# 32-row attention scores in pairs of heads, with the masked key stack placed by DMA

**Profile.** How to read it: one execution, slowest core, us unless ns; L and a number is a source line. 1 busy time by engine, 2 the same in 40 slices (tenths; PEclk the granted TensorE clock), 3 DMA queues, 4 the chain that set the end, 5 groups by cost and what they waited for, 6 DMA issues and landing times.

```text
span 1242.7 us, 25307 instructions
## 1 busy us (share of the span) xinstructions
PE 1045.0 (84%) x6717; PEld 739.9 (60%) x6718; DVE 740.6 (60%) x1659; ACT 770.0 (62%) x1787; POOL 507.3 (41%) x922
## 2 busy tenths in 40 slices
PE   4648889999999999999997899999925683799990
PEld 3524445555555555555543788888823463799990
DVE  7757567666676776666763544434458891455545
ACT  3425767788787877887875455555536450566653
POOL 2038773333323323332324033333331477366663
PEclk9879999999999999999998999999976797899995
DMA  9941110000000000000012311111161111455526
GB/s 200 174 61 43 36 39 4 2 0 0 0 0 0 0 0 0 0 0 0 1 34 103 99 48 44 43 47 43 32 190 36 54 52 52 125 141 140 141 75 203
DMA packets 77048, 70.18 MB, mean 56 GB/s; under 512 B 8428, under 2 KB 63480, under 8 KB 76982
## 3 DMA queue, kind: packets, MB, share of 16 engines
q1 hardware_dynamic: 67462, 52.09, 17.8%
q0 software_dynamic: 8864, 16.94, 4.1%
q10 hardware_dynamic: 656, 0.34, 0.1%
HBM read 40.40 MB, written 30.31 MB: 57 GB/s over the span
## 4 chain that ended last, share of the span: by engine, by line
PE 66%; POOL 11%; ACT 6%; DMA 5%; issue 5%; DVE 4%; SPq 2%; ACTq 0%; POOLq 0%
PE psum L1473 11%; PE psum L1454 10%; PE psum L1414 10%; POOL sorted_rows L1596 8%; PE psum L1358 6%; PE psum L1315 5%; PE psum L1230 3%; PE psum L1437 3%; DMA bias_rows<-bias_p 3%; PE psum L1232 3%; PE psum L1231 3%; ACT pT L1139 2%; PE psum L1304 2%; ACT kz L1107 2%; PE psum L1417 2%
## 5 line engine op out<-in xcount | busy, mean ns | idle before, releaser
L810 DVE TENSOR_REDUCE mpart<-psum 128x4 f32<-128x512 f32 x576 | 364.0, 686 | 181.7 <-PE psum L1417 104.2
L1139 ACT ACTIVATE pT<-psum 128x512 f32<-128x512 f32 (+3 forms) x768 | 338.5, 500 | 132.4 <-PE psum L1473 125.2
L1473 PE MATMUL psum<-qm,kz 128*128 128x512 f32 (+2 forms) x768 | 289.5, 406 | 9.6 <-ACT pT L1139 8.6
L1680 POOL TENSOR_SCALAR_AFFINE_SELECT pT<-pT 128x128 f32<-128x128 f32 x512 | 150.3, 304 | 338.8 <-ACT pT L1139 333.3
L1414 PE MATMUL psum<-kz,qs 128*128 128x512 f32 x576 | 236.3, 425 | 20.0 <-ACT qs L1110 17.3
L1473 PEld LDWEIGHTS psum<-qm,kz 128*128 128x128 f32 x768 | 140.4, 191 | 75.9 <-ACT pT L1139 58.2
L1454 PE MATMUL psum<-pT,Vs 128*32 128x512 f32 (+3 forms) x1536 | 164.5, 500 | 16.6 <-POOL pT L1680 16.5
L1414 PEld LDWEIGHTS psum<-kz,qs 128*128 128x128 f32 x576 | 107.8, 189 | 116.7 <-DVE mpart L810 80.3
L1596 POOL DMA_INDIRECT sorted_rows<-rows,slot_i x128 | 126.2, 986 | 81.8 <-issue 36.2
L1618 POOL DMA_INDIRECT expert_rows<-yo,destf x71 | 68.9, 970 | 159.4 <-ACT yo L1012 154.2
L1628 POOL DMA_INDIRECT expert_rows<-pyo,destf x78 | 92.8, 1189 | 62.3 <-DVE pyo L734 47.7
(11 more groups left out here) (218 smaller groups left out, 1774.1 us busy)
## 6 DMA issues: line engine op xcount, KB each, us to landing
praw<-in_w SPq DMA_DIRECT2D x39, 256.0 KB
yback<-expert_rows SPq DMA_DIRECT2D x16, 512.0 KB, 7.4
sorted_rows<-pad_rows SPq DMA_DIRECT2D x1, 5070.0 KB, 59.2
px<-sorted_rows SPq DMA_DIRECT2D x39, 130.0 KB, 3.1
sorted_rows<-pad_rows SPq DMA_DIRECT2D x1, 4615.0 KB, 29.9
xg<-sorted_rows SPq DMA_DIRECT2D x71, 65.0 KB, 1.8
wst<-in_W SPq DMA_DIRECT2D x4, 1024.0 KB, 6.6
xres<-in_x SPq DMA_DIRECT2D x4, 512.0 KB, 8.5
```

Source lines behind the costliest of these rows:

```text
L810: nc.vector.reduce_max(mpart[:, :, i, jt], psum[:, bank, :].rearrange("p (j k) -> p j k", j=HPG), AX).then_inc(sem("ring_vec"), 1)
L1139: nc.scalar.activation(pT[:, (g % 4) * HPG + j, 0:width], psum[:, bank, skip:skip + width], ACT.Exp, scale=HD ** -0.5).then_inc(sem("exp_d ...
L1473: nc.tensor.matmul(psum[:, 4 + (NB * n + u) % SCORES, 0:width + skip], kz[n % 2][:, j, jt * P:(jt + 1) * P], qm[n % 2][:, q0 - skip:q0 + w ...
L1680: nc.gpsimd.affine_select(out=blk, in_=blk, compare_op=ALU.is_ge, fill=0.0, base=0, pattern=[[1, P]], channel_multiplier=-1).then_inc(sem( ...
```

**Starting point.**

| | before |
|---|---|
| time, median of 3 (lowest to highest) | 1235.68 us (1235.36 to 1235.91) |
| profiled execution: its own time, its span | 1244.88 us, 1242.7 us |
| busy in the whole span: PE, DVE, ACT, POOL | 84%, 60%, 62%, 41% |
| busy in 290:530 us: PE, PEld, DVE, ACT, POOL | 237.1, 135.7, 165.1, 191.3, 79.0 us of 240 |
| granted TensorE clock in 290:530 us | 1.00 |
| DMA traffic in 290:530 us | 0 GB/s |

**Reference program.**

```python
q, k, v = (split_heads(lora_linear(xn, w_, a_, b_)) for ...)        # (4, 16, 1024, 8)
scores = jnp.einsum('bhqd,bhkd->bhqk', q, k) / jnp.sqrt(8.)
scores = jnp.where(jnp.tril(ones((S, S))), scores, -jnp.inf)
ctx = jnp.einsum('bhqk,bhkd->bhqd', softmax(scores), v)
x = x + lora_linear(merge_heads(ctx), wo, ao, bo) + moe_ffn(xn)     # 8 experts, top 2
...                                                                 # layer 2: gated scan and another moe_ffn
```

**Modification.** The "k" units no longer write four masked planes from ScalarE. Both halves of iteration n + 2's key stack are transposed late in iteration n, ScalarE copies each once to a staging tile `kst`, and the sync engine sends four DMAs a half, each moving one head's 32 partitions into its plane of `kz`; only the first two iterations' stacks are still written by ScalarE, zeros included. A score reads 32 partitions of `kz` and `qm` in place of 128. Scores are issued two at a time, for heads in neighbouring row groups and into different banks; the value products and the ring's products follow a pair. The scores have four PSUM banks in place of three, the ring three in place of four. The loop's turn holds six iterations (two turns) in place of two (six turns).

```diff
+        kst = [at(f"kst{i}", Z + 159744 + 2048 * i, [CHUNK], F32R) for i in range(2)]
...
-        RING, SCORES, OUT = 4, 3, 7
+        RING, SCORES, OUT = 3, 4, 7
...
-                if u == 6 and nxt:
-                    units.append((u, ("k", 1)))
...
                     units.append((u, ("k", 0)))
                 if u in (36, 38) and nxt2:
                     units.append((u, ("q", (u - 36) // 2)))
-                if u in (41, 44) and nxt:
+                if u == 40 and nxt2:
+                    units.append((u, ("k", 1)))
+                if u in (42, 44) and nxt:
                     units.append((u, ("m", int(u == 44))))
...
-            with eng.Fori(0, NIT - 5, 2) as turn:
-                body(2, turn)
-                body(3, turn)
+            with eng.Fori(0, NIT - 9, 6) as turn:
+                for n in range(2, 8):
+                    body(n, turn)
...
+            def key_stacks(n, turn):
+                if n < 0 or n + 2 >= NIT:
+                    return
+                for half in range(2):
+                    wait(sp, "ring_sca", upto(n, ("k", half)), PER_SCA, turn)
...
+                    wait(sp, "b_full", NB * n + (32 if half == 0 else NB), NB, turn)
...
+                    for j in range(HPG):
+                        r = slice(32 * j, 32 * j + 32)
+                        sp.dma_start(kz[n % 2][r, j, half * CHUNK:(half + 1) * CHUNK].bitcast(F32),
+                                     kst[half][r, :].bitcast(F32)).then_inc(sem(f"kz_in{half}"), 16)
...
-                if kind == "k":
-                    m = n + 2 if half == 0 else n + 1
-
-                    if m >= 2:
-                        wait(a, "b_full", NB * (m - 2) + (32 if half == 0 else NB), NB, turn)
+                if kind == "k" and n < 0:
                     for j in range(HPG):
-                        last = nc.scalar.activation(kz[m % 2][:, j, r], psum[:, bank, :], ACT.Copy,
+                        last = nc.scalar.activation(kz[n % 2][:, j, r], psum[:, bank, :], ACT.Copy,
                                                     scale=cst[:, C_HEAD + j:C_HEAD + j + 1])
+                elif kind == "k":
+                    if n >= 1:
+                        wait(a, f"kz_in{half}", 64 * n, 64, turn)
+                    last = nc.scalar.copy(kst[half][:], psum[:, bank, :])
...
                     if (i, jt) == (0, 0):
-                        count = upto(m - 2, ("q", 1)) if m - 2 >= -1 else len(FRONT)
+                        count = upto(m - 2, ("k", 1)) if m - 2 >= -1 else len(FRONT)
                         wait(pe, "ring_sca", count, PER_SCA, turn)
-                    if (i, jt) == (TPB // 2, TPB // 2):
-                        wait(pe, "ring_sca", upto(n, ("k", 1)), PER_SCA, turn)
+                        if m >= 2:
+                            wait(pe, "kz_in0", 64 * (m - 1), 64, turn)
+                    if (i, jt) == (TPB // 2, TPB // 2) and m >= 2:
+                        wait(pe, "kz_in1", 64 * (m - 1), 64, turn)
...
-                for u in range(NB):
+                def scores(u):
+                    g, j = divmod(u, HPG)
+                    if u == 0:
+                        wait(pe, "ring_sca", upto(n - 1, ("m", 1)), PER_SCA, turn)
+                    if not (n == 0 and u < SCORES):
+                        wait(pe, "exp_done", NB * n + u + 1 - SCORES, NB, turn)
+                    r = slice(32 * j, 32 * j + 32)
+                    jt = GROUPED[g][1]
+                    q0, width, skip = b_columns(g)
+                    nc.tensor.matmul(psum[:, RING + (NB * n + u) % SCORES, 0:width + skip],
+                                     kz[n % 2][r, j, jt * P:(jt + 1) * P],
+                                     qm[n % 2][r, q0 - skip:q0 + width],
+                                     start=True, stop=True).then_inc(sem("b_full"), 1)
+
+                for u in range(0, NB, 2):
                     if n >= 0:
-                        g, j = divmod(u, HPG)
...
-                        nc.tensor.matmul(psum[:, 4 + (NB * n + u) % SCORES, 0:width + skip],
-                                         kz[n % 2][:, j, jt * P:(jt + 1) * P],
-                                         qm[n % 2][:, q0 - skip:q0 + width],
-                                         start=True, stop=True).then_inc(sem("b_full"), 1)
-                    if u == 1 and n >= 1:
+                        scores(u)
+                        scores(u + 1)
+                    if u == 0 and n >= 1:
                         pv(n - 1, turn, NGROUPED - 1)
-                    if n >= 0 and u % HPG == HPG - 1 and u > HPG:
+                    if n >= 0 and u % HPG == 2 and u > HPG:
                         pv(n, turn, u // HPG - 1)
-                    for w in fills.get(u, ()):
+                    for w in fills.get(u, []) + fills.get(u + 1, []):
                         ring_fill_signal(n, turn, w, cn)
```

More of the change, by code:

```diff
@@ L310, in program @@
         by_vector = ("A", "o")
-        FRONT = [(0, ("k", 0)), (0, ("q", 0)), (0, ("q", 1))]
+        FRONT = [(0, ("k", 0)), (0, ("k", 1)), (0, ("q", 0)), (0, ("q", 1))]
         BACK = [(0, ("o", 1))]
@@ L348, in program @@
         PER_SCA = PER_ALL - PER_VEC
-        assert 2 * PER_ALL % RING == 0 and NB % SCORES == 0 and NGROUPED % 4 == 0
+        assert 6 * PER_ALL % RING == 0 and NB % SCORES == 0 and NGROUPED % 4 == 0
         assert len(ring_units(1)) == PER_ALL and len(ring_units(NIT - 3)) == PER_ALL
@@ L484, in _ @@
             sp.dma_start(bz[0:3, :], bias_rows).then_inc(sem("bz_in"), 16)
+            def key_stacks(n, turn):
[3 more added lines that the diff above has]
+                    wait(sp, "ring_sca", upto(n, ("k", half)), PER_SCA, turn)
+                    if turn is not None:
+                        sp.sem_inc(sem("sync_waited"), 1)
+                    wait(sp, "b_full", NB * n + (32 if half == 0 else NB), NB, turn)
+                    if turn is not None:
+                        sp.sem_inc(sem("sync_waited"), 1)
+                    for j in range(HPG):
+                        r = slice(32 * j, 32 * j + 32)
+                        sp.dma_start(kz[n % 2][r, j, half * CHUNK:(half + 1) * CHUNK].bitcast(F32),
+                                     kst[half][r, :].bitcast(F32)).then_inc(sem(f"kz_in{half}"), 16)
+            attention_iterations(sp, key_stacks)
             sp.wait_ge(sem("ring_full"), all_upto(NIT - 2, ("m", 1)))
@@ L1137, in body @@
                         _, width, skip = b_columns(g)
-                        bank = 4 + (NB * n + u) % SCORES
+                        bank = RING + (NB * n + u) % SCORES
                         nc.scalar.activation(pT[:, (g % 4) * HPG + j, 0:width], psum[:, bank, skip:skip + width],
@@ L1425, in ring_fill @@
                 elif w[0] == "k":
-                    m = n + 2 if half == 0 else n + 1
-                    wait(pe, "tok_ready", m + 1, 1, turn)
-                    src = tk[m % 2][:].rearrange("p x r -> p (x r)")
+                    wait(pe, "tok_ready", n + 3, 1, turn)
+                    src = tk[n % 2][:].rearrange("p x r -> p (x r)")
                 elif w[0] == "q":
@@ L1463, in body @@
                     fills.setdefault(u, []).append(w)
-                for u in range(NB):
-                    if n >= 0:
-                        g, j = divmod(u, HPG)
[L1467 to L1472, removed]
-                        nc.tensor.matmul(psum[:, 4 + (NB * n + u) % SCORES, 0:width + skip],
-                                         kz[n % 2][:, j, jt * P:(jt + 1) * P],
-                                         qm[n % 2][:, q0 - skip:q0 + width],
-                                         start=True, stop=True).then_inc(sem("b_full"), 1)
-                    if u == 1 and n >= 1:
+                def scores(u):
[12 more added lines that the diff above has]
+                for u in range(0, NB, 2):
+                    if n >= 0:
+                        scores(u)
+                        scores(u + 1)
+                    if u == 0 and n >= 1:
                         pv(n - 1, turn, NGROUPED - 1)
-                    if n >= 0 and u % HPG == HPG - 1 and u > HPG:
+                    if n >= 0 and u % HPG == 2 and u > HPG:
                         pv(n, turn, u // HPG - 1)
-                    for w in fills.get(u, ()):
+                    for w in fills.get(u, []) + fills.get(u + 1, []):
                         ring_fill_signal(n, turn, w, cn)
```

**Predicted.** TensorE was taken to set the pace in the attention loop. Per iteration 1.1 (TensorE) + 1.0 (ScalarE waits) - 0.4 (ring) = 1.7 us, over 15 iterations 25 us: 1210 us, range 1172 to 1246 us.

**Outcome.** The kernel now needs 6.0% more time.

The changed kernel takes 1309.42 us (median of 4, 1303.83 to 1314.64) against 1235.77 us before on the same chip: ratio 1.0596, 95% interval 1.0552 to 1.0640, slower by 73.7 us. The profiled execution took 1308.69 us with a span of 1306.6 us.

A forecast was written before the change was run, and what follows sets the result against it.

The forecast's parts named there:

- changes of tiling: TensorE, attention loop: leaving 128x128 tiling for score pairs adds one and a half round trips, about 0.34 us a group.
- save a start of 0.23 us: Attention loop scores: two 32-row scores in different row groups run together; four full-width scores save two starts, 0.46 us.
- the strongest way for the forecast to fail: Scores of a pair do not overlap: 2.5 us an iteration lost, 1273 us; slower was given 0.23.
- a round trip: TensorE leaving 128x128 tiling and coming back, read around the value product: some 0.24 us.
- all nine groups: TensorE's gain of some 0.12 us a group was counted in nine groups an iteration.
- The gain of 1.1 us an iteration: TensorE in the attention loop: starts saved less tiling changes paid, over nine groups, 1.1 us an iteration won.
- ScalarE's relief and the fourth score bank: Score weights wait 3.3 us an iteration for ScalarE; fewer copies and a fourth bank take back 1 us.
- the ring's three banks: Maxima products wait for VectorE; three banks in their ring give back perhaps 0.4 us an iteration.
- The key DMAs stayed off the path: Key DMAs start several microseconds ahead of their readers and so add no time.

**Why the prediction was wrong.**

The time forecast was 1210 us, in a range of 1172 to 1246, and 1309 was measured. The main cause of the measured outcome is twofold, and each half costs about as much as the other: issuing the scores in pairs, with value products and ring units behind a pair (35 us), and the 32-row form of the scores, with the changes of tiling and the longer spells at half clock that came with it (33 us). A chain of kernels gives the sizes (ratios to the kernel before, times 1236 us). "Whole planes" are scores that read all 128 partitions; an iteration's "tail" is the time from VectorE's reduction of its maxima to its next ring reduction, the "stage" the rest:

| step | ratio | the step alone |
|---|---|---|
| kernel before | 1 | |
| six iterations a loop turn, nothing else | 1.0070 | +8.7 us |
| and key DMAs, the new places of the "k" and "m" units, 3 ring and 4 score banks; whole planes, one score at a time | 1.0044 | -3.2 us |
| and scores in pairs, with what follows them behind the pair | 1.0327 | +35.0 us |
| and 32 rows of each plane (the changed kernel) | 1.0596 | +33.2 us |

The kernels did not all run on the same chip, each beside the kernel before. By the intervals of the ratios a step is uncertain by 2 to 3 us for the first three and by about 6 us for the last, so the two large steps can't be told apart in size, and the step of -3.2 us is hardly clear of nothing.

Point by point:

- That the two scores of a pair run together and save a start of 0.23 us was right. Both records of a full-width pair lie within 0.50 us, and what follows starts 0.43 us behind the pair's start. That they would not overlap was named as the strongest way for the forecast to fail; it is not what happened, and its 1273 us lie below the 1309 measured.
- The changes of tiling were priced at 0.34 us a group of four scores. That they cost time was right, the size was not, and this is the first step that failed. The price of a round trip, 0.24 us, was read from the value products and ended at the start of the first product behind one; that product then takes 0.34 us to the next start in place of 0.23. A 32-row pair costs 0.09 us to enter, 0.20 us to leave, and 0.10 us on the first product behind it. A group therefore adds 0.09 + 0.20 + 0.10 for its first pair and 0.09 for its second, and 0.11 where that pair goes straight to the value product (0.20 in place of 0.09): 0.59 us against 0.46 won. From one value product to the next, with four ring products, a mask product and four full-width scores between, it is 3.28 us before, 3.28 us in pairs of whole planes and 3.41 us with 32-row pairs: 0.13 us lost. The sum also took all nine groups as full-width, but 24 full-width scores are six groups. Narrower scores have a shorter start to save: the group with 256-column scores took 2.50 us with 32 rows and 2.14 us with whole planes. The gain of 1.1 us an iteration became a loss of 1.1 us (stage 29.2 us with whole planes, 30.3 us with 32 rows). The Trainium skill, TensorEngine Tiling (Array Packing), Key Properties, says that changing the mode, not just the tile, drains the engine; the trace agrees in that the added time lies at the changes of tiling, 0.09 us ahead of a pair and 0.20 and 0.10 us behind it.
- The order in pairs had no price at all in the sum. That is the step that was left out, and it cost 2.4 us an iteration: with whole planes the iteration is 37.7 us in pairs and 35.3 us one at a time. Most of it lies in the tail between the iterations (8.4 against 6.4 us), a chain from the maxima through TensorE's transposes, ScalarE's `qm` copies and the next first score to the first new maximum. In pairs, the transposes that carry the first maxima stand behind a score that waits for a bank and behind a value product (2.24 us behind the transposes of the key unit in place of 0.68 us), so the first `qm` copy came 4.6 us behind the maxima in place of 3.3 us; and the first ring product stands behind two scores and a value product, 1.11 us in place of 0.33 us. More of TensorE's work stands in the tail, where VectorE has no ring unit to reduce: 62 matmuls in pairs, busy for 7.83 of 8.43 us, and 52 one at a time, busy for 6.38 of 6.38 us. The stage has fewer in return (164 against 172) but did not get shorter (29.2 and 28.9 us). With 32-row scores four at a time it was worse: a tail of 11.4 to 13.5 us and 1.126 of the time before.
- That the clock stays at full speed was not written but assumed. After the stall at the loop's turn the granted clock was 0.50 from 443 to 453 us with 32-row pairs; with whole planes it was 0.50 over 423:428 us and 0.91 over the next 5 us. Early in the loop it was 0.50 from 155 to 180 us with 32 rows, behind a wait of 2.4 us for GpSimd's masked block; with whole planes, behind a wait of 2.1 us, it was 0.50 over 150:155 us and 0.92 over the next 5 us. Over 120:130 us it was 0.55 with 32 rows and 1.00 with whole planes. From the distances of the maxima, each with 1.1 us taken off for the steady loss, 32 rows cost 6.4, 7.2 and 2.4 us more than whole planes in the first two and in the one across the turn: 16 us, half of what the 32-row form cost. That these are the price of the clock is an estimate from these distances. That the clock came back later with the 32-row scores is what the one-step comparison shows; how the chip decides was not tried. A smaller part belongs to the pairs: with whole planes one at a time the clock was at 1.00 over 150:155 us, and at 0.71 over the 5 us in which the stall at the turn ended and 0.95 over the next 5 us.
- ScalarE's relief and the fourth score bank were to win 1.0 us, and the ring's three banks to give back 0.4, 0.6 us in all: too much, but the right way. With whole planes, one at a time, the steady iteration is 35.3 us against 35.6 us, a win of 0.3 us; the two terms were not measured apart. The key DMAs stayed off the path (2.0 us to landing), as said.
- The loop of six iterations a turn had no price. Put alone into the kernel before, it cost 8.7 us, of which its trace shows 6.0 us in the iteration across the turn: TensorE stands still for 3.5 us between the two passes, and half clock follows. The Trainium skill, Runtime: NRT & Kernel Launch, Instruction fetch mechanics, says that a taken branch outside the resident window stalls for a fetch. The trace agrees for six iterations a turn in the stall of 3.46 us, with 57 and 69 packets on the two instruction queues in place of 33 and 33; with two iterations a turn the kernel before shows no iteration over 35.64 us from the fourth on.

Two other causes were tried and fell. In the changed kernel with four ring banks, three score banks and the short loop the iterations without a turn still took 38.5 us, so the split of banks is not it. With the second key unit moved ahead of the tail the tail stayed at 8.45 us. The traces' totals, 1242.7 and 1306.6 us, are 64 us apart where the medians are 74 us apart, as the profiled execution before was itself 9 us slower than its median. That excess seems to lie outside the loop: from the first to the last maxima the two traces are 70.8 us apart, and outside them the trace before is the longer one, 700.1 against 693.2 us.

**What to carry to other kernels.**

Before packing matmuls into smaller tiles, count the changes of tiling per group and read the cost of the very change from a trace; a pair of row tiles between full-size products saved 0.23 us and paid 0.39 us. More tiles in a row would pay fewer changes, but the one run that tried it, four at a time, lost more in waits, so that it can pay is not shown here. Changing the grain in which an in-order engine interleaves two streams is a change of its own, to be priced in the stage with a serial chain (here the tail between the iterations), and to be measured apart. A loop body that is made longer to fit a divisibility rule can cost more than what it allowed: here 8.7 us, against the 3.2 us that the new banks, the key DMAs and the new places of units won together.

**What the runs showed of the hardware.**

- Entering a 32-row tiling from a 128x128 one cost 0.09 us, as entering the 32-column tiling did. Behind a 32-row pair the next start came 0.43 us after the pair's, 0.20 us more than one start of 0.23 us, and the first 128x128 product behind a change of tiling took 0.34 us to the next start in place of 0.23, behind a pair and behind a value product alike.
- Two 32-row scores of 512 columns in neighbouring row groups and different banks ran together, both records within 0.50 us. Four of 256 columns did too, in the kernel that issues four at a time: four records lie within 0.39 us (407.82 us), and the value product starts 0.32 us behind their start.
- After the stall of 3 to 4 us at the long loop's turn the granted clock was 0.50 in the three kernels compared here, which differ in more than one thing. It was back at 0.97 in 405:410 us in the kernel before with that loop (stall until 399.86 us), at 0.91 in 428:433 us with whole planes in pairs (stall until 423.20 us), but only in 453:458 us with 32-row pairs (stall until 441.58 us).
- In the changed kernel with the old banks and a loop of two iterations, ScalarE stood still for 4.4 us behind a turn, though the kernel before has the same loop and no such stall. That was not explained.
